# Row operands stored by groups of rows and loaded by quads of heads, and most of two normalisations moved into the last group of each attention layer

## Chip, cores and metric

One core of a Trainium2 chip runs one program. The metric is the device time of one execution in microseconds (us), median of three runs. The engines are TensorE (PE), VectorE (DVE), ScalarE (ACT), GpSimd (POOL) and SyncE (SP), which here only issues DMAs.

## The reference

2048 tokens of width 128, 16 heads of width 8, 8 experts. Two transformer layers follow each other:

```
x = x + attn0(layernorm(x))        # per query: softmax over the best 64 of 1984 keys by an index score, and the last 64 keys
x = x + ffn(layernorm(x)), where ffn(z) is
    z = z + msa(layernorm(z)*ln1_w + ln1_b)      # all 2048 keys, 16 heads
    z = z + moe(layernorm(z)*ln2_w + ln2_b)      # logits = z @ gate_w + gate_b, argmax picks one expert per token
```

The kernel's `y` is the inner `z`: the layer-normalised `x`. So a layernorm (for `y`) is followed at once by the layernorm of its result (for the second attention), and after the second attention comes a layernorm for the router.

## The kernel before

Tokens lie in 16 tiles of 128 and in 4 groups of 512 (`TILES`, `GROUPS`, `TPG` = 4 tiles a group). Each engine has its own program and waits on counted semaphores; what an engine or the SP queue does is done strictly in the order written.

**Prologue of a layer** (`prologue(a)` on PE, ACT, DVE). For each group: DVE normalises 4 tiles (L1067), PE transposes them (L695), PE projects q, k and v, and q and k are split into three bf16 parts each. The last of the parts that a group gets is written by DVE at L1129. Then DVE and PE take a window maximum per query and head (L1144), from which DVE makes the "shifts", in three bf16 parts (ending at L1081, semaphore `s_ms`).

**Row operands.** The scores are a product over 51 rows per head: 48 rows of q or k parts and 3 rows of ones or shifts. These layouts are made through DRAM by the SP queue, in this order in layer 1 (the second layer):

1. `store_parts` (L400): 12 stores of a full [128, 2048] bf16 part (512 KB each), 6 for k and 6 for q, once all four groups are done
2. `load_k` (L415): two loads of 48 partitions that fill all of `KA`, 3 MB in all
3. `load_q` (L437): four loads of 192 KB into `QA` for the first group
4. `store_shifts` (L419, L422): a DMA transpose of the shifts (128 partitions by 768 columns), then 8 small stores
5. `load_q` again (L444): the shift rows into `QA`; with the first two of these, PE can start the scores
6. the experts' weights (16 loads) and the clearing of the sorted tokens' rows

In layer 0 the order is the same up to 4; DVE, before it scans index scores (L1177, L1190), waits for all 12 stores to have landed, because it reuses their source `Mq`. Masks are turned by DMA transposes of their own (L452, 128 by 2048).

**Attention** runs over 4 groups of queries, 4 quads of heads each, 16 steps of 128 keys a quad (`GSTEPS` = 64 steps a group). In a step PE makes 4 units of scores (L840; in layer 0 with the mask, L849), ACT takes exp of 2 units (layer 0) or 3 units (layer 1) at a time (L656), and PE multiplies with the values (L863). DVE copies the outputs once a quad (L1290). Steps 2 to 7 of a group also carry the tail of the group before: transposes (L875, L882), output projection (L888), residual (L1309) and, on DVE, the statistics of its 4 tiles (L1322).

**Behind attention 0** DVE does, for all 16 tiles, serially: statistics of the last group's 4 tiles (L1053), moments (L1056), variance plus epsilon (L1058); POOL raises it to the power -1/2 (L586); four short DVE instructions refine it (L1061 to L1064); 16 tiles are normalised into `y` (L1067; `y` lies over `tie`); then statistics, moments, power and refinement once more for `y`. Only then is the first tile of the next prologue written.

**Behind attention 1** the same is done once for the router, followed by 16 transposes on PE (L977), 4 evictions on ACT (L666), 16 small products (L982, 2 passes each) and the addition of the gate's bias (L1392). POOL adds `y` to `x` meanwhile (L583), ahead of its power (L586) in its own order. Routing, scatter, experts and gather follow; they aren't touched.

Of the kernel before, what the change touches and what calls it, by code (L numbers as in the profile page):

```python
# [7 lines left out]
I32 = mybir.dt.int32  # L8
ALU = mybir.AluOpType
# [3 lines left out]
P = 128  # L13
S = 2048
D = 128
# [42 lines left out]
SHIFT_STORES = 16 * (P // H)  # L58
NONE = TILES // 2

# [44 lines left out]
def build(nc, in_, out):  # L105
    ctx = ExitStack()
    with ctx:
# [159 lines left out]
        s_id0 = sem("identity_zeroed")  # L267
# [22 lines left out]
        s_nq_ps = sem("q_norms_summed")  # L290
# [7 lines left out]
        s_kb_ps = sem("k_norm_spread")  # L298
# [6 lines left out]
        s_ka = sem("k_operand_loaded")  # L305
# [15 lines left out]
        s_zeros = sem("routing_constants_begun")  # L321
        s_rc = sem("routing_constants_then_residuals_ready")
        s_g_ps = sem("gate_scores_ready")
        s_rank_ps = sem("token_ranks_ready")
# [50 lines left out]
        def _(sp):  # L375
# [26 lines left out]
            def load_k(a):  # L402
                sp.wait_ge(s_kd, 16 * SLOTS * (a + 1))
                if a:
                    sp.wait_ge(s_qk, LUNITS)
                else:
                    sp.wait_ge(s_init, 1)
                    for hx in range(2):
                        rows = slice(64 * hx + KQ, 64 * hx + KROWS)
                        sp.dma_start(KA[rows, :, :].rearrange("p j (c n) -> p (j c) n", n=QG),  # L410
                                     key_ones[0:KROWS - KQ, :].unsqueeze(1).to_broadcast(
                                         [KROWS - KQ, PAIRS * S // QG, QG])).then_inc(s_ka, 16)
# [12 lines left out]
            def load_q(G, hh, rows=True, shifts=True):  # L425
# [4 lines left out]
                if rows:  # L430
                    if g == 0 and hh == 0:
                        sp.wait_ge(s_qd, 16 * SLOTS * (a + 1))
# [45 lines left out]

            store_parts(0)
            load_k(0)  # L480
# [16 lines left out]
            load_k(1)  # L497
            for hh in range(PASSES):
                load_q(GROUPS, hh, shifts=False)
# [6 lines left out]
            for hh in range(PASSES):  # L506
                load_q(GROUPS, hh, rows=False)
# [5 lines left out]
            sp.wait_ge(s_zeros, 3)  # L513
# [21 lines left out]
        def _(pool):  # L535
# [21 lines left out]
            for n in range(4):  # L557
                if n == 3:

                    pool.wait_ge(s_qd, 16 * SLOTS * 2)  # L560
                    pool.wait_ge(s_kd, 16 * SLOTS * 2)

                    nc.gpsimd.memset(zeros[:, :], 0.0).then_inc(s_zeros, 1)
                    nc.gpsimd.memset(before[:, :], 1.0).then_inc(s_zeros, 1)
                    nc.gpsimd.memset(earlier[:, :, :], 1.0).then_inc(s_zeros, 1)
                    nc.gpsimd.memset(ones_all[:, :], 1.0).then_inc(s_rc, 1)
                    for i in range(2):
                        nc.gpsimd.memset(sums[:, i, 0:NONE, :], 0.0).then_inc(s_rc, 1)
                    nc.gpsimd.iota(full[:, :].bitcast(I32), pattern=[[P, TILES]], base=0, channel_multiplier=0
                                   ).then_inc(s_rc, 1)  # L570
                    nc.gpsimd.iota(slot[:, :].bitcast(I32), pattern=[[1, SLOT_TILES]], base=0, channel_multiplier=0
                                   ).then_inc(s_rc, 1)
                    pool.wait_ge(s_zeros, 3)

                    nc.gpsimd.affine_select(out=before[:, :], in_=before[:, :], compare_op=ALU.is_ge, fill=0.0,
                                            base=-1, pattern=[[1, P]], channel_multiplier=-1).then_inc(s_rc, 1)

                    nc.gpsimd.affine_select(out=earlier[:, :, :], in_=earlier[:, :, :], compare_op=ALU.is_ge,
                                            fill=0.0, base=-1, pattern=[[1, E], [-1, E]], channel_multiplier=0
                                            ).then_inc(s_rc, 1)  # L580
# [5 lines left out]
                nc.gpsimd.tensor_tensor(rs[:, :], ve[:, :], mhalf[:, :], ALU.pow).then_inc(s_pow, 1)  # L586
                if n == 0:

                    nc.gpsimd.memset(VA[:, :, :, :], 1.0).then_inc(s_ones, 1)
                    pool.wait_ge(s_ones, 1)  # L590

                    pool.wait_ge(s_xg, GROUPS)
                    nc.gpsimd.tensor_tensor(x[:, :, :], x[:, :, :], bo[:, :].unsqueeze(1).to_broadcast([P, TILES, D]),
                                            ALU.add).then_inc(s_ones, 1)
# [14 lines left out]
        def _(act):  # L609
# [54 lines left out]
            for g in range(GROUPS):  # L664
                act.wait_ge(s_xt_ps, 2 * GROUPS + g + 1)
                nc.scalar.activation(xT[:, g * QG:(g + 1) * QG], Sp[:, g, :], ACT.Identity, scale=colb[:, 6:7],  # L666
                                     bias=colb[:, 7:8]).then_inc(s_xT, 1)

# [18 lines left out]
        def _(pe):  # L687
# [10 lines left out]
            def prologue(a):  # L698
# [3 lines left out]
                for g in range(GROUPS):  # L702
# [25 lines left out]
                    for tt in range(TPG):  # L728
                        t = g * TPG + tt
                        last = mm(Po[:, 0, t * H:(t + 1) * H], sqq[:, tt * P:(tt + 1) * P], hmask[:, :],  # L730
                                  start=True, stop=True, skip_group_check=True)
                    last.then_inc(s_nq_ps, 1)
# [92 lines left out]
            def scores(G, s, units=(0, 1, 2, 3)):  # L825
# [3 lines left out]

                if s % (GSTEPS // PASSES) == 0 and units[0] == 0:  # L830
                    pe.wait_ge(s_qa[hq // 2], 64 * (G + 1))
# [89 lines left out]

            def second_layer_groups():
                ahead = 0
                for e in range(LEXPS[1]):
                    for u in range(3 * e, min(3 * e + 3, LUNITS)):
                        G, s = GROUPS + u // GUNITS, u // 4 % GSTEPS
                        scores(G, s, (u % 4,))
                        if u % 4 == 3 and G > GROUPS:
# [11 lines left out]
            def attention(a):  # L940
                pe.wait_ge(s_ka, 32 * (a + 2))
# [32 lines left out]
            for g in range(GROUPS):  # L974
                pe.wait_ge(s_xg, 2 * GROUPS + g + 1)
                for tt in range(TPG):
                    last = nc.tensor.transpose(Sp[:, g, tt * P:(tt + 1) * P], y[:, g * TPG + tt, :], ident[:, :])  # L977
                last.then_inc(s_xt_ps, 1)
# [521 lines left out]
```

## Time and profile before

| | |
|---|---|
| median of 3 runs | 1451.27 us (1449.5 to 1451.54) |
| profiled execution, its own time | 1451.51 us |
| its span, first to last instruction | 1449.4 us |
| mean granted clock of TensorE | 0.910 |
| busy share of the span: PE / ACT / DVE / POOL | 82% / 71% / 35% / 4% |
| first scores of layer 0 / layer 1 | 152.37 / 832.37 us |
| last residual of layer 0 / layer 1 begins | 723.81 / 1321.82 us |

Times in the rows are counted from the span's start. The profiled execution lies 0.24 us above the median, and its time is 2.1 us more than its span. A busy share is an average over stages with different limits, so the rows below are taken stage by stage.

### The profile page before, as it was taken

The numbers are of one execution on the slowest core, as the hardware profiler recorded it, in microseconds if no ns is written. First come the engines' busy times: TensorE is split into PE (matmuls) and PEld (weight loads), VectorE is DVE, ScalarE is ACT, GpSimd is POOL, SyncE is SP. The second block draws the span as 40 slices with busy tenths as digits, with TensorE's granted clock in tenths as the row PEclk, the third lists the DMA queues.
The fourth block names the chain that finished last, engine by engine and source line by source line (L and its number), as shares of the span: only waits on it lengthen the run. The fifth ranks groups of instructions, "written<-read, shape, count | busy, mean of one in ns | idle before, by whom it ended". The sixth has DMA issues, their size and how long they took to land.

```text
span 1449.4 us, 27424 instructions
## 1 busy us (share of the span) xinstructions
PE 1187.5 (82%) x11383; PEld 330.7 (23%) x11384; DVE 502.8 (35%) x2077; ACT 1024.6 (71%) x972; POOL 58.8 (4%) x66
## 2 busy tenths in 40 slices
PE   4742799999999999999836099999999999995192
PEld 2310122222222222222222011121111112113192
DVE  5899287338733872100167000010000001003251
ACT  2300688978897879899622099999999998992051
POOL 2100000000000000000010000000000000002404
PEclk9955799999999999999969589999999999997596
DMA  1482102001210020000005750000000000000212
GB/s 49 175 117 41 29 16 43 17 14 17 43 17 14 16 43 17 14 2 2 1 1 194 107 155 12 1 12 12 1 12 1 12 12 1 1 1 0 73 31 73
DMA packets 72226, 50.70 MB, mean 35 GB/s; under 512 B 40534, under 2 KB 65942, under 8 KB 72086
## 3 DMA queue, kind: packets, MB, share of 16 engines
q1 hardware_dynamic: 71062, 46.68, 14.4%
q0 software_dynamic: 1024, 2.10, 0.5%
q8 instruction: 94, 1.54, 0.4%
q14 instruction: 46, 0.38, 0.1%
HBM read 21.57 MB, written 18.22 MB: 27 GB/s over the span
## 4 chain that ended last, share of the span: by engine, by line
PE 60%; issue 12%; DVE 9%; ACT 9%; DMA 4%; POOL 3%; SPq 2%; POOLq 0%; DVEq 0%; ACTq 0%
PE Po L863 26%; PE SX L840 17%; ACT Pb L656 9%; PE SX L849 6%; PE Po L767 3%; DVE cand L1190 2%; DMA OT<-OT 2%; PE SX L1008 2%; SPq L400 2%; PE Po L1018 1%; PE Po L875 1%; POOL sorted_tokens L599 1%; POOL QA L603 1%; DMA q_rows<-Mq 1%; DVE sw L1177 1%
## 5 line engine op out<-in xcount | busy, mean ns | idle before, releaser
L656 ACT ACTIVATE Pb<-SX 128x1024 f32<-128x1024 f32 (+1 forms) x854 | 958.2, 1207 | 236.0 <-PE SX L849 160.3
L863 PE MATMUL Po<-Pb,VA 128*9 128x512 f32 x4096 | 537.6, 597 | 6.6 <-DVE OT L1290 4.3
L840 PE MATMUL SX<-QA,KA 51*128 51x512 bf16 x2048 | 406.5, 387 | 58.7 <-DMA QA<-shift_rows 33.0
L1290 DVE COPY OT<-Po 128x512 f32<-128x512 f32 x32 | 22.1, 691 | 649.9 <-PE Po L863 649.5
L840 PEld LDWEIGHTS SX<-QA,KA 51*128 51x128 bf16 x2048 | 94.4, 93 | 541.4 <-ACT Pb L656 433.8
L1190 DVE MAX8 cand<-sw 128x8 f32<-128x32 f32 x1024 | 122.7, 196 | 2.2
L849 PE MATMUL SX<-MT,masking 32*32 32x512 bf16 x4096 | 112.9, 388 | 0.8 <-issue 0.8
L863 PEld LDWEIGHTS Po<-Pb,VA 128*9 128x9 f32 x4096 | 61.3, 88 | 173.8 <-issue 161.2
L1177 DVE SCALAR_TENSOR_TENSOR sw<-Po,tie 128x512 f32<-128x512 f32 x48 | 33.2, 691 | 65.7 <-PE Po L767 65.6
L767 PE MATMUL Po<-kiT,qiT 64*128 64x512 f32 x96 | 53.9, 641 | 0.0
L849 PEld LDWEIGHTS SX<-MT,masking 32*32 32x32 bf16 x4096 | 35.5, 88 | 75.0 <-issue 75.0
L767 PE MATMUL SX<-kiT,qiT 64*128 64x512 f32 x32 | 27.6, 972 | 27.2 <-DVE sw L1177 26.7
L673 ACT ACTIVATE attT<-SX,colb 128x128 f32<-128x128 f32 x24 | 10.9, 457 | 45.2 <-PE SX L1000 45.2
L586 POOL TENSOR_TENSOR rs<-ve,mhalf 128x16 f32<-128x16 f32 x4 | 11.7, 2916 | 696.2 <-DVE ve L1058 696.0
L695 PE MATMUL SX<-ident,att 128*128 128x128 f32 x32 | 6.4, 332 | 38.8 <-issue 21.0
L1198 DVE MAX8 top<-cand 128x8 f32<-128x64 f32 (+3 forms) x112 | 36.7, 328 | 3.7
L1203 DVE TENSOR_SCALAR_CACHE_REDUCE Mq<-sw,top 128x2048 bf16<-128x2048 f32 x16 | 37.5, 2346 | 0.6
L1199 DVE MATCH_REPLACE8 cand<-top,cand 128x64 f32<-128x64 f32 (+3 forms) x112 | 34.7, 310 | 0.0
L1000 PE MATMUL SX<-ident,KA 128*128 128x128 f32 x24 | 6.8, 294 | 28.2 <-DMA KA<-sorted_tokens 28.2
L617 ACT ACTIVATE xT<-SX,colb 128x512 f32<-128x512 f32 x4 | 3.1, 772 | 34.4 <-PE SX L695 34.4
L875 PE MATMUL Po<-ident,OT 128*128 128x128 f32 x128 | 21.4, 292 | 6.9 <-DVE att L1296 5.3
L1008 PE MATMUL SX<-attT,KA 128*128 128x128 f32 x192 | 26.8, 285 | 0.3 <-ACT attT L673 0.3
(176 smaller groups left out, 614.2 us busy)
## 6 DMA issues: line engine op xcount, KB each, us to landing
KA<-k_rows SPq DMA_DIRECT2D x4, 1536.0 KB
QA<-q_rows SPq DMA_DIRECT2D x32, 192.0 KB
k_rows<-Ks SPq DMA_DIRECT2D x10, 512.0 KB, 4.8
q_rows<-Qs SPq DMA_DIRECT2D x10, 512.0 KB, 5.1
MT<-in_w SPq DMA_DIRECT2D x16, 256.0 KB, 5.8
sorted_tokens<-Mq SPq DMA_DIRECT2D x1, 1536.0 KB, 10.0
KA<-sorted_tokens SPq DMA_DIRECT2D x4, 384.0 KB, 5.2
sorted_results<-KA SPq DMA_DIRECT2D x4, 384.0 KB, 2.7
```

The lines of the kernel that those rows point to most:

```text
L656: nc.scalar.activation(Pb[:, u % WRING:u % WRING + w, :], SX[:, u % RING:u % RING + w, :], ACT.Exp).then_inc(s_exp, 1)
L767: mm(index_bank(t, c)[:, 0:CHUNK], qiT[:, t * P:(t + 1) * P], kiT[:, c * CHUNK:(c + 1) * CHUNK], start=True, stop=True).then_inc(s_idx_ps, 1)
L840: last = mm(SX[:, u % RING, :], KA[rows, j, kt * P:(kt + 1) * P], QA[rows, j, :], start=True, stop=a == 1, skip_group_check=True)
L849: last = mm(SX[KEY_BLOCK * b:KEY_BLOCK * (b + 1), (4 * m + R) % RING, :], masking[rows, rows], MT[rows, g % 2, BLOCKS * g4 + b, :], start= ...
L863: last = mm(Po[32 * R:32 * R + VW, 0, :], VA[:, BLOCKS * g4 + rr, 4 * hq + R, :], Pb[:, (4 * m + R) % WRING, :], start=(r == 0), stop=(r = ...
L875: last = nc.tensor.transpose(Mi[:, i * P:(i + 1) * P], OT[:, i // 2, i % 2, tt * P:(tt + 1) * P], ident[:, :])
L1008: last = mm(Sp[:, j % 2, c * P:(c + 1) * P], w1s[:, j % 2, c * P:(c + 1) * P], xsT[:, j % 2, :], start=True, stop=True)
L1177: return v.scalar_tensor_tensor(out=sw[:, cols], in0=bank[:, 0:CHUNK], scalar=0.0, in1=tie[:, cols], op0=ALU.max, op1=ALU.add)
L1190: last = v.max(cand[:, 8 * at:8 * at + 8], sw[:, c * CHUNK + n:(c + 1) * CHUNK:CHUNK_STRIPES])
L1198: link(v.max(top8[:, :], best))
L1199: link(v.match_replace(best, top8[:, :], best, TAKEN))
L1203: link(v.tensor_scalar(Mq[:, t % 2, :], sw[:, :], top8[:, 7:8], None, ALU.is_lt, ALU.add, accum_out=masked_keys[:, t:t + 1]))
```

## The change

- `store_parts` stores each part by groups: 48 stores of [128, 512] (128 KB each) instead of 12 of 512 KB, each group's twelve as soon as its parts are ready.
- `load_k` is cut into four quads of heads (two loads of 48 partitions by 2 by 2048 each). Layer 0 loads all four ahead of the shifts, as before. Layer 1 loads only quad 0 and the first half of `QA` ahead of the shifts, and the rest behind the shifts' rows. The rows of ones are loaded at the start of the kernel. PE waits for quad 0, and then, ahead of the second quad's scores, for the other three.
- In the last group of layer 0, DVE computes `y` for tiles 0 to 11 and their second moments; behind the attention only tiles 12 to 15 remain. The second statistics aren't taken from `y` any more: its mean is 0, and its variance is the old variance times the square of the inverse deviation.
- In the last group of layer 1, DVE adds `y` to `x` and normalises tiles 0 to 11, and PE transposes them, and makes their gate scores, in steps 20 to 30 (`GATE_STEPS` 20, 24, 28, with scores two steps later), in the bank `Mi` that the tails use; DVE evicts what ACT evicted. Behind the attention only the last group remains.
- The sum of the q norms has no semaphore of its own any more.

```diff
@@ SP
             def store_parts(a):
-                for part, slots, dram, done in ((Ks, K_PART, kd_[a], s_kd), (Qs, Q_PART, qd[a], s_qd)):
-                    sp.wait_ge(s_ks if part is Ks else s_qs, GROUPS * (a + 1))
-                    for slot in range(SLOTS):
-                        src = part[:, slots[slot], :] if slots[slot] < 2 else Lo[:, int(part is Ks), :]
-                        sp.dma_start(dram[:, slot, :], src).then_inc(done, 16)
+                for g in range(GROUPS):
+                    cols = slice(g * QG, (g + 1) * QG)
+                    for part, slots, dram, ready, done in ((Ks, K_PART, kd_[a], s_ks, s_kd),
+                                                           (Qs, Q_PART, qd[a], s_qs, s_qd)):
+                        sp.wait_ge(ready, GROUPS * a + g + 1)
+                        for slot in range(SLOTS):
+                            src = part[:, slots[slot], cols] if slots[slot] < 2 else Lo[:, int(part is Ks), cols]
+                            sp.dma_start(dram[:, slot, cols], src).then_inc(done, 16)
...
+            def load_k(a, hq):
+                sp.wait_ge(s_kd, ROW_STORES * (a + 1))
                 if a:
-                    sp.wait_ge(s_qk, LUNITS)
...
+                    sp.wait_ge(s_qk, LUNITS - (QUADS - 1 - hq) * (GUNITS // QUADS))
+                js = slice(2 * hq, 2 * hq + 2)
                 rows = kd_[a].rearrange("(j hx d) s n -> hx (d s) j n", hx=2, d=DH)
                 for hx in range(2):
-                    sp.dma_start(KA[64 * hx:64 * hx + KQ, :, :], rows[hx]).then_inc(s_ka, 16)
+                    sp.dma_start(KA[64 * hx:64 * hx + KQ, js, :], rows[hx][:, js, :]).then_inc(s_ka[min(hq, 1)], 16)
...
             store_parts(1)
-            load_k(1)
-            for hh in range(PASSES):
-                load_q(GROUPS, hh, shifts=False)
+            load_k(1, 0)
+            load_q(GROUPS, 0, shifts=False)
             store_shifts(1)
...
-            for hh in range(PASSES):
-                load_q(GROUPS, hh, rows=False)
+            load_q(GROUPS, 0, rows=False)
+            load_k(1, 1)
+            load_q(GROUPS, 1)
+            for hq in range(2, QUADS):
+                load_k(1, hq)
@@ POOL
+            guess(1, 0, EARLY)          # EARLY = 12: the power, for columns first to last of 16
+            guess(2, 0, EARLY)
+            guess(3, EARLY, TILES)
+            guess(4, EARLY, TILES)
...
-                    pool.wait_ge(s_res, 2 * GROUPS)
-                    nc.gpsimd.tensor_tensor(x[:, :, :], x[:, :, :], y[:, :, :], ALU.add).then_inc(s_rc, 1)
...
+            guess(5, 0, EARLY)
+            guess(6, EARLY, TILES)
@@ PE
+            def gate_transpose(g):
+                pe.wait_ge(s_xg, 2 * GROUPS + g + 1)
...
+                for tt in range(TPG):
+                    last = nc.tensor.transpose(Mi[:, tt * P:(tt + 1) * P], y[:, g * TPG + tt, :], ident[:, :])
+                last.then_inc(s_xt_ps, 1)
+
+            def gate_scores(g):
+                pe.wait_ge(s_xT, 2 * GROUPS + g + 1)
+                for tt in range(TPG):
+                    t = g * TPG + tt
+                    last = mm(Mi[:, tt * E:(tt + 1) * E], xT[:, t * P:(t + 1) * P], gw[:, :], start=True, stop=True)
+                last.then_inc(s_g_ps, 1)
@@ DVE
+            def moments_of_normalised(first, last):
+                part = slice(first, last)
+                link(v.tensor_tensor(rt[:, part], rs[:, part], rs[:, part], ALU.mult))
+                link(v.tensor_tensor(mv[:, part, 1], mv[:, part, 1], rt[:, part], ALU.mult))
+                link(v.memset(mv[:, part, 0], 0.0))
+
+            def second_layer_input(n, first, last):
+                moments(first, last)                 # bn_aggr of each tile
+                inverse_deviations(n, first, last)   # variance + eps, POOL's power, four refining instructions
+                for t in range(first, last):
+                    done = normalise(y[:, t, :], x, t)
+                link(done)
+                moments_of_normalised(first, last)
+                inverse_deviations(n + 1, first, last)
+
+            def router_input(n, first, last):
+                moments(first, last)
+                inverse_deviations(n, first, last, lambda: add_residual(first, last))   # x += y while POOL works
+                for t in range(first, last):
+                    done = normalise(y[:, t, :], y, t)
+                    if t % TPG == TPG - 1:
+                        done.then_inc(s_xg, 1)
...
+                    if g == GROUPS - 1:
+                        if a == 0:
+                            second_layer_input(1, 0, EARLY)
+                        else:
...
+                            router_input(5, 0, EARLY)
...
             attention(0)
             dve.wait_ge(s_res, GROUPS)
-            statistics(x, 1, TILES - TPG)
-            for t in range(TILES):
-                last = normalise(y[:, t, :], x, t)
-            link(last)
-            statistics(y, 2)
+            statistics(x, EARLY)
+            second_layer_input(3, EARLY, TILES)
             prologue(1, y)
...
-            statistics(y, 3, TILES - TPG)
...
+            statistics(y, EARLY)
+            router_input(6, EARLY, TILES)
+            router_turned(GROUPS - 1)
+            router_scores(GROUPS - 1)
```

## Rows read from the trace of the kernel before

**Rows 1.** The chain that ended last, by time: start us, us, what.
```profile
724.51 20.30 issue
...
796.85 26.89 DMA OT<-OT
828.23 2.02 DMA shift_rows<-OT
830.62 1.62 DMA QA<-shift_rows
832.37 1.06 PE SX L840 x4
...
1322.59 4.50 POOL x L583
```

**Rows 2.** The timeline between attention 0 and the next prologue.
```profile
724.53 0.87 DVE L1053 BATCH_NORM_STATS2 st<-x 128x6 f32<-128x128 f32 x4
725.44 1.17 DVE L1056 BATCH_NORM_AGGREGATE mv<-st 128x2 f32<-128x6 f32 x16
...
726.89 2.92 POOL L586 TENSOR_TENSOR rs<-ve,mhalf 128x16 f32<-128x16 f32 x1 [681.88 <-DVE ve L1058]
729.91 0.18 DVE L1061 TENSOR_TENSOR rt<-rs 128x16 f32<-128x16 f32 x1 [3.10 <-POOL rs L586]
...
730.75 4.19 DVE L1067 TENSOR_SCALAR tie<-x,mv,rs 128x128 f32<-128x128 f32 x16
...
744.80 1.09 PE L695 MATMUL SX<-ident,att 128*128 128x128 f32 x4 [21.03 <-issue]
```

**Rows 3.** The timeline of the SP queue (issues only).
```profile
3.47 0.43 SPq L391 DMA_DIRECT2D w_k<-in_wkT  x1
...
776.04 0.83 SPq L400 DMA_DIRECT2D k_rows<-Ks  x2
...
777.74 3.66 SPq L400 DMA_DIRECT2D k_rows<-Ks  x3
```

**Rows 4.** Stretches; granted clock, DMA's share and its GB/s stand last.
```profile
778.00:792.00 14.00, 12.99 (x46) 4.16 (x46) 9.20 (x14) 0.00 (x0) 0.00 (x0) 0.81 1.02 402
792.00:820.00 28.00, 1.38 (x5) 0.29 (x4) 6.57 (x17) 0.00 (x0) 1.60 (x10) 0.59 1.07 153
```

**Rows 5.** DMA issues by kind; the last number is the median to landing, us.
```profile
MT<-Mq SPq DMA_TRANSPOSE x16, 4.3
```

**Rows 6.** DVE's timeline in both prologues; in brackets its idle time.
```profile
31.16 0.67 DVE L1129 TENSOR_TENSOR Mq<-Pb,Ks 128x512 bf16<-128x512 f32 x1
...
41.69 3.88 DVE L1110 TENSOR_TENSOR Pb<-Pb,Qs 128x512 f32<-128x512 f32 x1
...
71.57 0.69 DVE L1177 SCALAR_TENSOR_TENSOR sw<-SX,tie 128x512 f32<-128x512 f32 x1 [1.53 <-DMA q_rows<-Mq]
...
755.93 0.67 DVE L1129 TENSOR_TENSOR Mq<-Pb,Ks 128x512 bf16<-128x512 f32 x1
...
795.46 0.42 DVE L1081 TENSOR_TENSOR OT<-ok,OT 128x256 bf16<-128x256 f32 x1
```

**Rows 7.** The timeline behind attention 1.
```profile
1336.21 3.73 PE L982 MATMUL SX<-gw,xT 128*128 128x8 f32 x32
...
1340.04 0.29 DVE L1392 TENSOR_TENSOR Mq<-SX,gb 128x128 f32<-128x128 f32 x1 [4.63 <-PE SX L982]
```

**Rows 8.** Stretches of layer 1 without and with a tail: PE, PEld, DVE, ACT busy.
```profile
932.00:942.00 10.00, 9.52 (x69) 1.48 (x65) 0.00 (x0) 10.00 (x9) 0.00 (x0) 1.00 0.00 0
952.00:972.00 20.00, 18.95 (x136) 5.62 (x136) 5.14 (x15) 16.63 (x13) 0.00 (x0) 1.00 0.07 13
```

**Rows 9.** The timeline of attention: tail transposes, and two copies of a quad's outputs.
```profile
621.56 0.69 DVE L1290 COPY OT<-Po 128x512 f32<-128x512 f32 x1 [17.83 <-PE Po L863]
...
867.08 0.69 DVE L1290 COPY OT<-Po 128x512 f32<-128x512 f32 x1 [67.25 <-PE Po L863]
...
955.99 0.66 PE L875 MATMUL Po<-ident,OT 128*128 128x128 f32 x4
```

More of the change, by code:

```diff
@@ L58 @@
 SHIFT_STORES = 16 * (P // H)
+ROW_STORES = 16 * SLOTS * GROUPS
 NONE = TILES // 2
+EARLY = TILES - TPG
+GATE_STEPS = tuple(20 + 4 * g for g in range(GROUPS - 1))
 MASK = 2.0 ** 117
@@ L477, in careful @@
                     sp.wait_ge(c.md, 16 * (i + 1))
+            load_key_ones()
             store_parts(0)
-            load_k(0)
+            for hq in range(QUADS):
+                load_k(0, hq)
             store_shifts(0)
@@ new lines, in _ @@
+            for i in range(2):
+                nc.gpsimd.memset(sums[:, i, 0:NONE, :], 0.0).then_inc(s_rc, 1)
+            nc.gpsimd.iota(full[:, :].bitcast(I32), pattern=[[P, TILES]], base=0, channel_multiplier=0
+                           ).then_inc(s_rc, 1)
+            nc.gpsimd.iota(slot[:, :].bitcast(I32), pattern=[[1, SLOT_TILES]], base=0, channel_multiplier=0
+                           ).then_inc(s_rc, 1)
+            pool.wait_ge(s_id0, 7)
+            nc.gpsimd.affine_select(out=before[:, :], in_=before[:, :], compare_op=ALU.is_ge, fill=0.0,
+                                    base=-1, pattern=[[1, P]], channel_multiplier=-1).then_inc(s_rc, 1)
@@ L663, in _ @@
             attention(1)
[L664 to L667, printed above, removed]
             def scale_tile(j):
@@ L973, in _ @@
             pe.wait_ge(s_exp, FIRST_EXP[2])
[L974 to L978, printed above, removed]
-            for g in range(GROUPS):
-                pe.wait_ge(s_xT, 2 * GROUPS + g + 1)
-                for t in range(g * TPG, (g + 1) * TPG):
-                    last = mm(X[:, 1, t * E:(t + 1) * E], xT[:, t * P:(t + 1) * P], gw[:, :], start=True, stop=True)
-            last.then_inc(s_g_ps, 1)
+            gate_transpose(GROUPS - 1)
+            gate_scores(GROUPS - 1)
             pe.wait_ge(s_place, 1)
@@ L1046, in _, with statistics @@
             link = chain(s_chain)
-            def statistics(src, n, first=0):
+            def statistics(src, first=0, loaded=True):
                 for t in range(first, TILES):
-                    if n == 0 and t % TPG == 0:
+                    if not loaded and t % TPG == 0:
                         dve.wait_ge(s_x[t // TPG], 16)
@@ L1054, in statistics, with moments, inverse_deviations @@
                 link(last)
-                for t in range(TILES):
-                    last = v.bn_aggr(mv[:, t, :], st[:, t, :])
-                link(last)
-                v.tensor_scalar(ve[:, :], mv[:, :, 1], EPS, None, ALU.add).then_inc(s_var, 1)
+            def moments(first, last):
+                for t in range(first, last):
+                    done = v.bn_aggr(mv[:, t, :], st[:, t, :])
+                link(done)
+            def inverse_deviations(n, first, last, meanwhile=None):
+                part = slice(first, last)
+                v.tensor_scalar(ve[:, part], mv[:, part, 1], EPS, None, ALU.add).then_inc(s_var, 1)
+                if meanwhile:
+                    meanwhile()
@@ L1348, in _ @@
             dve.wait_ge(s_init, 1)
-            statistics(x, 0)
+            statistics(x, loaded=False)
+            moments(0, TILES)
+            inverse_deviations(0, 0, TILES)
             dve.wait_ge(s_const, 2 + COPIES)
```

144 lines of the change are left out of this document (77 added, 67 removed).

## The prediction, made before the changed kernel was run

> **What bounds the kernel now.** I read the summary of the chain that ended last first: PE holds 60% of it, in the two attention stages. The change touches neither's inner loop, so what matters is the rest of the chain, read in order of time. It has four places that the change reaches.
>
> In layer 0's prologue DVE is done at 70.04 us and stands 1.53 us until the row stores have landed [rows 6]. Between the layers the chain shows 20.30 us without any PE work [rows 1]; the timeline there is a single file of DVE and POOL instructions [rows 2]. Ahead of layer 1's scores the chain holds one transfer, the DMA transpose of the shifts, for 26.89 us [rows 1]; DVE had its source ready at 795.88 (795.46 + 0.42) [rows 6], and the scores start at 832.37 [rows 1]. The stretches say what that transpose stands behind: the DMA engines are at full share all the way to 820, at 402 GB/s while the stores run and at 153 GB/s while `KA` and `QA` are loaded [rows 4]. `KA` is 3.15 MB and the four pieces of `QA` 0.79 MB; with the transpose's own bytes that is the 28 us times 153 GB/s of the second stretch. Behind attention 1, 17.7 us pass from 1322.59 to the end of the gate's bias at 1340.33 [rows 1, 7].
>
> **Layer 0's stores (A).** DVE waits for 12 stores, 6.3 MB, all issued after the last group. At 402 GB/s [rows 4] they take 15.6 us and 2 to land, so they began near 54 us. In the changed kernel three quarters of the bytes leave during the prologue, whose first parts are ready at 31.8 (31.16 + 0.67 [rows 6]). A [128, 512] part of 128 KB needs about 0.42 us of issue (0.83 for two of today's first stores [rows 3], 0.43 for a 64 KB load [rows 3]), so twelve need some 5.5 us with the gaps. The last twelve, issued from 54 on, land near 62, before 70.04. DVE then waits for nothing: **-1.5 us**, no more, as the tile scans behind it are DVE's own serial work up to the first scores. The reverse bound is under the rivals.
>
> **Between the layers (C).** Each piece for 4 tiles instead of 16: statistics of 4 tiles 0.91 as before; moments 4 x 0.073 = 0.30; epsilon and the way to POOL 0.28; the power p, and 0.10 back; four refining instructions 0.84 (729.91 to 730.75); normalising 4 tiles, 4 x 0.26 = 1.05, and 0.05; three short instructions for the new moments 3 x 0.21 = 0.63; then again 0.28, p, 0.10, 0.94; and the first four tiles for the transpose 1.20 [rows 2]. The sum is 6.7 + 2p. The power isn't shown at 4 columns. At 16 it takes 2.92 [rows 2]. If it goes by columns, p = 0.73; if it is all fixed cost, p = 2.92. The other POOL instruction in the rows, the addition of 2048 columns in 4.50 us [rows 1], is a plain case of time by columns, so I take 0.73. That gives 8.1 against 20.3: **-12.2 us** (-7.8 with the fixed cost).
>
> What moved into the last group, for 12 tiles: moments 0.9, twice the power (2.2) and its way (0.4), twice 0.84, normalising 3.1, 0.6 of short ones, in all near 10 us, 12 if the power is all fixed. It begins when DVE's tail work is done, and DVE is idle then for 17.83 us until the next quad's copy [rows 9]. It is hidden; without that cover it would delay a copy, and PE's next quad, by its whole length.
>
> **Ahead of layer 1's scores (D).** The groups' stores start at 756.6 (755.93 + 0.67 [rows 6]), and the fourth group's are ready at 776.04 [rows 3], so a group comes every 6.5 us; twelve issues take 5.5, so no backlog. The last twelve are issued by 781.7 and landed by 783.8. `KA` quad 0 and half of `QA` are 0.79 + 0.39 = 1.18 MB; at 153 GB/s [rows 4] 7.7 us, so done by 791.5, 4.4 us before the shifts are ready at 795.88. Nothing is then ahead of the transpose. A free one, of a mask, takes 4.3 us for 2048 columns [rows 5]; this has 768. I take 4.3; going by columns, but not under the 2.02 us of any small DMA here [rows 1], gives 2.0. From the transpose's landing at 823.74 to the scores 8.63 us pass (eight stores, then the shift rows) [rows 1], unchanged, as PE waits for the same first two loads. So the scores start at 795.9 + 4.3 + 8.6 = 808.8: **-23.5 us** (-22.5 to -25.8). Behind them on SP now stand six loads of `KA` and two of `QA` with their shift rows, 2.75 MB, 18 us, done near 829; the experts' weights follow, and the next `QA` load is not needed before the group's half. PE needs quad 1 after 34.7 us (832.37 to 867.08 [rows 1, 9]), at 843.5, so 14 us are to spare.
>
> **Behind attention 1 (E).** Statistics 0.91, moments 0.30, epsilon 0.28; then DVE adds 512 columns (0.69, as its copies of that size [rows 9]) while POOL should work. Both read SBUF with two operands, and when POOL added in the prologue a DVE instruction of 0.67 us took 3.88 [rows 6], so I put the power behind the addition: 0.69 + 0.73 + 0.10. Refining 0.84; four tiles 1.05 and 0.20; four transposes after an idle time 1.09 [rows 2]; eviction 0.74 and 0.05; eight passes of the gate's product, 8/32 of 3.73 = 0.93 [rows 7], and 0.10; bias 0.2; two small conversions that were hidden before 0.4. That is 8.6 against 17.7 (10.8 with the fixed power): **-9.2 us** (-7.0). POOL's 4.50 us addition [rows 1], which held the power back, goes.
>
> **The gate's work inside layer 1's last group (F).** Three times four transposes at 0.66 [rows 9] and eight passes at 0.12 [rows 7]: 4.8 us of PE. A stretch without a tail has ACT busy 10.0 of 10 and PE 9.52 [rows 8], so PE has hardly room. A tail's 28 matmuls cost ACT 20 - 16.63 = 3.4 us [rows 8], 0.12 each; 36 at that price are 4.3. Spread over ten steps, a part hides in PE's 5%: I take **+4.0 us** (0 if all hides, 4.8 if nothing). DVE's part, 12 tiles' power, addition and normalising, near 9 us, has the same kind of cover as above.
>
> The removed semaphore and the ones loaded early cost nothing: neither was waited for last.
>
> **Sum.** -1.5 - 12.2 - 23.5 - 9.2 + 4.0 = -42.4. Against the profiled execution's own 1451.5, which is 0.24 above the median, that is 1409.1; against the median, **1408.9 us**.
>
> **Rivals.**
>
> *The smaller stores move slower (chance 0.09).* Nothing shows the rate of 128 KB stores. The nearest rates are 402 GB/s of the 512 KB ones and 153 of the loads [rows 4]; 64 KB in 0.43 us are 152 too. A group is 1.57 MB. It costs nothing down to 213 GB/s (7.4 us a group, done by 786.2 + 2 + 7.7). At 153, a group takes 10.3 and all four 41.1: layer 0 is landed at 31.8 + 41.1 + 2 = 74.9 (3.4 later than now instead of 1.5 earlier), layer 1's scores start at 756.6 + 41.1 + 7.7 + 12.9 = 818.3. Gain 28: 1423. For it: each store is a quarter in size. Against it: `KA`'s rows of 4 KB are as long as the stores', so it isn't the length of a piece that makes 153 of 402; the stores read 128 partitions and the loads write 48, and it looks like a matter of partitions, and the new stores keep 128.
> The Trainium skill, page "SBUF — State Buffer", section on the DMA port swizzle, says that a DMA's bandwidth depends on how many of 16 ports its partitions reach, and that partitions 0 to 63 reach 8; the two rates agree in kind, and by it the stores keep theirs. The same page's section on the setup-cost knee speaks against this change: it gives 138 GB/s for transfers of 64 KiB and 224 for 256 KiB. By that rule the sum's gain would lie between 42 us (at 224) and 19 us (at 138), so 1409 to 1432.
>
> *The 26.89 us are the transpose's own (0.07).* Layer 0's took 22.4. Then D shrinks to 1.0 us: 1431. For it: it is the one transfer with this shape. Against: DMA moves at full share throughout, and a mask's transpose, 2.7 times as large, takes 4.3 [rows 5].
>
> *An issue costs the same whatever its size (0.03), the other side.* Nine of today's twelve stores took 1.22 us each (3.66 for three [rows 3]). If 48 did, layer 0's would be landed at 31.8 + 58.6 + 2 = 92.4, 20.8 later than now, and layer 1's scores would start at 756.6 + 58.6 + 7.7 + 12.9 = 835.8, 3.4 later. With C, E and F at -17.4 that is +6.8: 1458. It decides from 1.15 us an issue on. Against: the first ones took 0.42, and 512 KB in 1.22 us is just the queue waiting at 402 GB/s or so.
>
> *The quads behind the shifts come too late (0.03).* Below about 85 GB/s PE stands at the second quad; at 70 GB/s some 6 us: 1415.
>
> **How the numbers follow.** The forecast's case has 0.72: its ends are 1402.6 (transpose 2.0, gate's work hidden) and 1417.3 (power all fixed, gate's work in full, transpose a microsecond longer). The rest, 0.06, is something unseen. The range 1401 to 1424 takes in this case, the late quads and the slower stores at 153 GB/s; outside are the transpose's own time, the issue cost and most of the unseen. What a measurement here can tell from no change is 0.2%, 3 us; faster 0.95, same 0.02, slower 0.03.
>
> **What would show it.** Each step by one row of the trace after: DVE's index scan without a wait for `q_rows` (A); the power at 4 columns near 0.7 and a gap on PE between the layers near 8 (C); twelve stores issued in 5.5 us, the shifts' transpose landed about 4 us after its issue, and layer 1's first scores 13 us after DVE's last shift part instead of 36.5 (D); bias 8.6 us after the last residual (E); ACT's busy share in steps 20 to 30 of the last group (F). I am wrong if stores are still landing when the shifts are ready, or if the transpose takes 20 us with an empty queue.

## The result, and the profile after

The changed kernel takes 1413.82 us (median of 4 runs, 1411.89 to 1414.31) against 1451.4 us of the kernel before on the same chip (4 runs, 1449.5 to 1454.35): a ratio of 0.9736, 95% interval 0.9722 to 0.9751. It is 37.6 us faster; 42.4 were forecast. The two profiled executions differ by 37.1 us in span (1449.4 to 1412.3), and since every stretch between two landmarks can be read in both, that difference can be cut up without a remainder:

| stretch | before | after | difference | forecast |
|---|---|---|---|---|
| start to the first scores of layer 0 (A) | 152.37 | 151.01 | -1.36 | -1.5 |
| attention 0 and its tail | 572.13 | 573.06 | +0.93 | 0 |
| gap between the layers (C) | 20.30 | 8.67 | -11.63 | -12.2 |
| prologue 1 | 51.08 | 50.11 | -0.97 | 0 |
| shifts ready to first scores (D) | 36.49 | 13.57 | -22.92 | -23.5 |
| first quad of layer 1 | 34.71 | 35.70 | +0.99 | 0 |
| quads between, and the tail | 426.65 | 426.56 | -0.09 | 0 |
| second quad of the last group (F) | 28.78 | 33.00 | +4.22 | +4.0 |
| last residual to the first routing reduction (E) | 17.86 | 9.57 | -8.29 | -9.2 |
| routing to the end | 109.03 | 111.05 | +2.02 | 0 |

The chain that ended last (start us, us, what), in the two places where rows 1 show it waiting:

```profile
724.08 8.66 issue
...
782.87 2.76 DMA OT<-OT
...
788.88 1.07 SPq L429
790.63 3.64 DMA shift_rows<-OT
794.65 1.63 DMA QA<-shift_rows
796.42 1.06 PE SX L850 x4
```

The gap of 20.30 us is one of 8.66, and the transfer of 26.89 us is one of 2.76. What stands behind the transpose has grown, though: the shift rows' last store lands 3.64 us after its issue, where rows 1 have 2.02.

The timeline between the layers, which answers to rows 2:

```profile
725.01 0.38 DVE L1082 BATCH_NORM_AGGREGATE mv<-st 128x2 f32<-128x6 f32 x4
...
725.67 1.01 POOL L571 TENSOR_TENSOR rs<-ve,mhalf 128x4 f32<-128x4 f32 x1 [112.23 <-DVE ve L1088]
...
727.58 1.12 DVE L1142 TENSOR_SCALAR tie<-x,mv,rs 128x128 f32<-128x128 f32 x4
...
729.50 1.01 POOL L571 TENSOR_TENSOR rs<-ve,mhalf 128x4 f32<-128x4 f32 x1 [2.83 <-DVE ve L1088]
...
732.74 1.09 PE L704 MATMUL SX<-ident,att 128*128 128x128 f32 x4 [9.40 <-issue]
```

The same single file of DVE and POOL, with a quarter of the tiles. A power of 4 columns takes 1.01 us.

SP's issues of the last group's stores, of the loads behind them and of the shifts' transpose (against rows 3):

```profile
763.41 0.91 SPq L405 DMA_DIRECT2D k_rows<-Ks  x2
764.37 0.45 SPq L405 DMA_DIRECT2D k_rows<-Mq  x1
764.86 1.44 SPq L405 DMA_DIRECT2D k_rows<-Ks  x3
766.34 2.41 SPq L405 DMA_DIRECT2D q_rows<-Qs  x5
768.80 0.45 SPq L405 DMA_DIRECT2D q_rows<-Mq  x1
769.35 0.88 SPq L422 DMA_DIRECT2D KA<-k_rows  x2
...
782.87 1.24 SPq L426 DMA_TRANSPOSE OT<-OT  x1
```

Twelve stores of 128 KB leave in 5.84 us (763.41 to 769.25), 0.49 each; the groups start at 744.00, 750.81, 757.62 and 763.41, so no group waits for the one before. It is close for the last: the third group's stores leave until 763.34, 0.07 us ahead of it. `KA`'s first quad is issued at 769.35, 13.5 us ahead of the transpose. The stretches (granted clock, DMA's share and its GB/s last) say that this was enough, against rows 4:

```profile
763.00:769.00 6.00, 3.59 (x9) 1.63 (x11) 3.25 (x7) 0.00 (x0) 0.00 (x0) 0.52 0.81 268
...
769.00:778.00 9.00, 8.46 (x33) 2.42 (x32) 7.23 (x12) 0.00 (x0) 1.45 (x10) 0.94 0.88 169
778.00:782.00 4.00, 2.10 (x9) 0.52 (x7) 3.43 (x7) 0.00 (x0) 0.00 (x0) 1.00 0.00 0
```

From 778 on nothing moves, 4.9 us before the shifts are ready. In layer 0, DVE's index scan starts without a wait in brackets, where rows 6 have 1.53 us:

```profile
70.36 0.69 DVE L1252 SCALAR_TENSOR_TENSOR sw<-SX,tie 128x512 f32<-128x512 f32 x1
```

In the last group of layer 0, the normalising of 12 tiles takes 11.6 us of DVE (602.75 to 614.33), and the quad's copy behind it still waits for PE, for 6.26 us where rows 9 have 17.83:

```profile
620.60 0.69 DVE L1365 COPY OT<-Po 128x512 f32<-128x512 f32 x1 [6.26 <-PE Po L873]
```

That group's quads stay as long as they were: 34.81, 31.06, 31.12 and 29.40 us, before 34.76, 31.15, 31.14 and 29.43. So this work is hidden.

Behind attention 1 (rows 7), from the epsilon to the bias:

```profile
1293.11 0.69 DVE L1117 TENSOR_TENSOR x<-x,tie 128x512 f32<-128x512 f32 x1
1293.28 1.38 POOL L571 TENSOR_TENSOR rs<-ve,mhalf 128x4 f32<-128x4 f32 x1 [114.21 <-DVE ve L1088]
...
1298.95 1.88 PE L946 MATMUL Po<-gw,xT 128*128 128x8 f32 x8 [0.91 <-DVE xT L1131]
1300.86 0.19 DVE L1137 TENSOR_TENSOR Mq<-Po,gb 128x32 f32<-128x32 f32 x1 [1.97 <-PE Po L946]
```

And DVE's copies of quad 0 and quad 1 in layer 1's last group, 33.00 us apart; before, all quads without a tail were 28.78 apart (a copy and its 28.09 us of idle time):

```profile
1190.78 0.69 DVE L1365 COPY OT<-Po 128x512 f32<-128x512 f32 x1 [7.59 <-PE Po L873]
...
1223.78 0.69 DVE L1365 COPY OT<-Po 128x512 f32<-128x512 f32 x1 [4.82 <-PE Po L873]
```

The 7.59 us of idle time before the first of them are what is left of DVE's cover after the normalising of 12 tiles.

### The profile page after: what moved, and what is told of

Read it like the earlier page. It is cut to its first block, busy times and chain, and to the rows that moved or that the text cites. A ratio compares the mean times of both kernels' runs of the same rounds, so it can differ in the third digit from the quotient of the medians.

```text
span 1412.3 us, 27517 instructions
## 1 busy us (share of the span) xinstructions
PE 1188.8 (84%) x11383; PEld 331.3 (23%) x11384; DVE 506.0 (36%) x2075; ACT 1022.7 (72%) x968; POOL 57.1 (4%) x68
## 4 chain that ended last, share of the span: by engine, by line
PE 60%; issue 17%; DVE 10%; ACT 7%; POOL 3%; DMA 2%; SPq 0%; POOLq 0%; DVEq 0%; ACTq 0%
PE Po L873 25%; PE SX L850 16%; ACT Pb L670 7%; PE SX L859 7%; PE Po L775 3%; DVE cand L1265 3%; PE SX L1031 2%; PE Po L1041 2%; PE Po L885 1%; PE SX L758 1%; POOL sorted_tokens L613 1%; POOL QA L617 1%; DVE sw L1252 1%; DVE cand L1274 1%; DVE top L1273 1%
## 5 line engine op out<-in xcount | busy, mean ns | idle before, releaser
L571 POOL TENSOR_TENSOR rs<-ve,mhalf 128x12 f32<-128x12 f32 (+2 forms) x7 | 14.6, 2084 | 1200.6 <-DVE ve L1088 1200.6
L1370 DVE RECIPROCAL rec<-Po 128x16 f32<-128x16 f32 x32 | 8.2, 258 | 51.2 <-PE Po L885 51.2
## 6 DMA issues: line engine op xcount, KB each, us to landing
sorted_tokens<-Mq SPq DMA_DIRECT2D x1, 1536.0 KB, 11.3
```

## The experiments

Three sets of runs, each on a chip of its own: e1 to e4 ran beside a kernel before of 1450.68 us, e5 to e8 beside one of 1451.13, e9 and e10 beside one of 1449.89. The first question is how much of D belongs to the stores and how much to the order and the cut of the loads; the second, what C, E and F are made of; the third, what the clock does to the stages that nobody touched.

**e1: all row operands of layer 1 ahead of the shifts, stores still spread.**

```diff
             store_parts(1)
-            load_k(1, 0)
-            load_q(GROUPS, 0, shifts=False)
+            for hq in range(QUADS):
+                load_k(1, hq)
+            for hh in range(PASSES):
+                load_q(GROUPS, hh, shifts=False)
             store_shifts(1)
```

> The changed kernel, with layer 1's load order put back: all of KA and QA ahead of the shifts' transpose; the stores stay by groups. If the queue ahead of the transpose is what cost the time, 3.15 + 0.79 MB leave from 769.4 us on at about 155 GB/s, so until 795; the transpose lands near 799 instead of 785.6, and the time is 12 to 14 us longer than the changed kernel's 1413.8 (1426 to 1428). If the earlier stores alone did it and the order is indifferent, 1414.

Measured: 1419.05 us (1418.15 to 1420.01), ratio 0.978 (0.9764 to 0.9796). D is 20.51 us, 6.9 more than with the change whole, and far less than expected: the loads moved at 180 GB/s and more, not at 153. Even with all loads ahead of the transpose, the spread stores and the loads in quarters had together taken 16.0 us of D's 22.9. Which of the two made the loads quicker this run can't say; e9 can.

**e2: twelve whole stores behind the last group, the new order of loads kept.**

```diff
-ROW_STORES = 16 * SLOTS * GROUPS
+ROW_STORES = 16 * SLOTS
...
-                for g in range(GROUPS):
-                    cols = slice(g * QG, (g + 1) * QG)
...
-                            sp.dma_start(dram[:, slot, cols], src).then_inc(done, 16)
+                            sp.dma_start(dram[:, slot, :], src).then_inc(done, 16)
```

> The changed kernel with twelve whole stores of 512 KB behind the last group, as before; the load order stays changed. If the order is the greater part: stores land near 781 instead of 770.6, quad 0 and half of QA end near 788, the transpose lands near 791 instead of 785.6: 5 to 6 us, and 1.2 in layer 0, so 1420 to 1421. If the spread stores were the greater part of the 23 us, 1435 or more.

Measured: 1415.21 us (1414.35 to 1415.94), 0.9754 (0.9738 to 0.977). D is 15.62 us, and layer 0's scan waits again, 2.06 us. The stretches of its trace:

```profile
770.00:778.00 8.00, 7.99 (x30) 2.11 (x28) 6.42 (x10) 0.00 (x0) 0.00 (x0) 0.90 1.02 405
778.00:786.00 8.00, 3.80 (x15) 0.94 (x13) 7.11 (x15) 0.00 (x0) 1.46 (x10) 0.95 1.03 278
```

and of its chain:

```profile
784.81 5.46 DMA OT<-OT
...
795.92 2.03 DMA shift_rows<-OT
```

The whole stores move at 405 GB/s, the small ones at 268 with the engines at 0.81 share: a large store makes better use of the engines, a small one starts earlier. D is only 2.05 us more than with the change whole, where the expectation had 5 to 6. With the loads behind the shifts only 1.18 MB follow the stores, and the transpose still lands 5.5 us after its issue, not 27: 2.7 more than with the change whole, of which the last store of the shifts, 2.03 instead of 3.64, gives 1.6 back; the rest, 1.0, lies in when SP's issues start and how long they take. So either half of the change, with the loads cut into quarters, removes most of D: 36.5 with nothing changed, 20.5 with the spread stores, 15.6 with the new order, 13.6 with both. They overlap and can't be added.

**e9: as e1, but `KA` loaded whole, by two DMAs of 1.5 MB; e10: e1 once more beside it.** Run last, to settle what e1 had left: is the rate of a load a matter of how it is cut?

```diff
-                js = slice(2 * hq, 2 * hq + 2)
+                js = slice(0, 2 * QUADS)
...
-            for hq in range(QUADS):
-                load_k(1, hq)
+            load_k(1, 0)
```

> The kernel of e1 (stores spread over the groups, all row operands of a layer loaded ahead of the shifts, both layers) with KA loaded by one DMA per half (1.5 MB each) where e1 has four of 393 KB per half; QA as in e1. Theory (the way the loads are cut makes their rate): KA crosses at the 135 to 153 GB/s that the two whole loads had in the kernel before and not at e1's 181 to 192, so its 3.1 MB take 20.5 to 23 us instead of 16 to 17, layer 1's transpose lands 4 to 7 us later than e1's 793.2, the time from the shifts to the first scores is 25 to 27 us (e1: 20.5), the whole about 1425 us. Rival (the rate was low only because stores and loads shared the engines): with the stores spread the whole loads run at e1's rate too, the shifts wait 20.5 us as in e1, the whole is e1's 1419 us within 2.

> The kernel of e1 once more, on the same chip as e9, so that the two differ by the cut of the KA loads alone. Every theory: 1418 to 1420 us, 20 to 21 us from the shifts to layer 1's first scores; a difference from e1 above 1 us would be the scatter of this measurement.

Measured: e9 1423.11 us (1421.84 to 1424.41), 0.9812 (0.9796 to 0.9828); e10 1418.94 us (1418.76 to 1420.16), 0.9789 (0.9773 to 0.9805). The stretch of loads and the chain, first of e9:

```profile
772.00:796.00 24.00, 7.65 (x30) 1.98 (x28) 12.13 (x25) 0.00 (x0) 0.00 (x0) 0.73 1.04 136
```

```profile
782.32 17.65 DMA OT<-OT
804.51 2.03 DMA shift_rows<-OT
```

and of e10:

```profile
772.00:788.00 16.00, 7.85 (x32) 2.08 (x29) 12.36 (x25) 0.00 (x0) 0.00 (x0) 0.86 1.03 181
```

```profile
782.72 10.70 DMA OT<-OT
...
798.65 2.03 DMA shift_rows<-OT
```

The same bytes to the same partitions, 48 a load, with the stores gone in both, run at 136 GB/s as two DMAs and at 181 as eight, and both fill the engines' time. The theory of the cut holds (D is 26.38 and 20.14 us, 25 to 27 and 20 to 21 expected). Along this order D now has a sum: 36.5 before; 26.4 with the stores spread; 20.1 with `KA` cut into quads; 13.6 with the loads behind the shifts.

**e3: all 16 tiles normalised behind attention 0.**

```diff
-                            second_layer_input(1, 0, EARLY)
+                            pass
...
-            second_layer_input(3, EARLY, TILES)
+            second_layer_input(1, 0, TILES)
```

> The changed kernel with all 16 tiles of the layer boundary normalised behind attention 0 again, still without the second statistics. By the prediction's prices, with the power's measured 1.01 us at 4 and 2.92 at 16 columns: 12 moments 0.9, 12 normalisations 3.1, twice 1.9 for the power, so +7.8 us: 1421.6. If the work inside the last group were not hidden, part of this would come back, and the time would be under 1420; if the power were the whole gain, under 1418.

Measured: 1417.05 us (1416.18 to 1418.78), 0.977 (0.9753 to 0.9786). Its chain:

```profile
722.43 16.44 issue
```

The gap is 7.78 us longer. It still is 3.85 short of the 20.30 before: that is the second set of statistics, which the change dropped. The whole shows only 3.2 of the gap's 7.8 us, and the expectation had named a time under 1420 as a sign that the work inside the last group is not hidden. The stretches say otherwise: with and without that work the last group's quads are equally long (34.81, 31.06, 31.12 and 29.41 us here), and no time comes back there. What is shorter lies elsewhere: the prologue took 48.81 us instead of 50.11, attention 0 with its tail 571.89 instead of 573.06, the first quad of layer 1 34.03 instead of 35.70. In each of them the clock rose earlier or fell later (its instants stand under "Put at nothing").

**e4: the gate's three early groups behind attention 1.**

```diff
-                        if u % 4 == 3 and G == 2 * GROUPS - 1:
-                            if s in GATE_STEPS:
-                                gate_transpose(GATE_STEPS.index(s))
...
-            gate_transpose(GROUPS - 1)
-            gate_scores(GROUPS - 1)
+            for g in range(GROUPS):
+                gate_transpose(g)
+                gate_scores(g)
```

> The changed kernel with the gate's transposes and products of groups 0 to 2 moved from steps 20 to 30 to behind attention 1 (their tiles are still normalised early). If these 36 matmuls are what made the quad of the last group 4.2 us longer, that quad falls back from 33.0 to 28.8 us, while the end gets three serial turns of transposes 1.1, eviction 0.9, products 1.9 and bias 0.2, some 12.5 us: +8 us, 1422. If the 4.2 us came from DVE's work in the last group, the quad stays at 33.0 and the time is 1426.

Measured: 1417.76 us (1415.94 to 1419.73), 0.9769 (0.9753 to 0.9785). E is 20.84 us, 11.27 more; less the 4.22 us of F that is 7.1, near the 8 expected, while the whole time rose by 3.9 (its profiled execution by 5.7, with a first quad of layer 1 that is 1.7 us shorter). The quad's copies of its trace:

```profile
1190.09 0.69 DVE L1361 COPY OT<-Po 128x512 f32<-128x512 f32 x1 [7.59 <-PE Po L873]
1218.87 0.69 DVE L1361 COPY OT<-Po 128x512 f32<-128x512 f32 x1 [28.09 <-PE Po L873]
```

28.78 us again: the 36 matmuls are the whole of F. The 12 tiles' normalising, which stayed in the group, costs nothing. In the stretch from 1192 to 1212 ACT is busy 19.81 us without the gate's matmuls and 17.96 with them, PE 19.09 and 19.56: with them PE sets the pace. Three times (0.66 + 1.06) are 5.16 us of PE work, of which 4.2 show.

**e5: the gate's matmuls by single tiles, one transpose or product a step.**

```diff
-GATE_STEPS = tuple(20 + 4 * g for g in range(GROUPS - 1))
+GATE_STEPS = tuple(18 + 12 * g for g in range(GROUPS - 1))
...
+                            for gg, first in enumerate(GATE_STEPS):
+                                if 0 <= s - first < TPG:
+                                    gate_transpose(gg, [s - first])
+                                if 0 <= s - first - 6 < TPG:
+                                    gate_scores(gg, [s - first - 6])
```

> The changed kernel with the gate's 36 matmuls spread: one tile's transpose or product per step, groups begun at steps 18, 30 and 42 instead of blocks of four at 20 to 30. If PE's 5% of room is used where a block is small enough, the 4.2 us that they cost shrink to 1 to 2 us, and the time falls by 2 to 3 us. If PE is simply the bound there and every matmul adds its length, the 4.2 us stay.

Measured: 1411.57 us (1408.63 to 1412.16), 0.9717 (0.9693 to 0.9742). The last group's quads take 30.95, 30.64 and 28.43 us where they are 28.78, 28.78 and 27.83 without such work: 2.17 + 1.86 + 0.60 = 4.6, not less than 4.2. Spreading finds no slack; the matmuls add nearly their length (4.6 of 5.16 us) wherever they stand.

**e6: 26 products of no use ahead of layer 1's scores**, between the flag and the attention, to have the clock up when the scores begin.

```diff
+            def keep_busy(n):
+                for i in range(n):
+                    mm(Sp[:, i % 4, :], masking[:, :], Ks[:, 0, 0:QG], start=True, stop=True)
...
+            keep_busy(26)
             attention(1)
```

> The changed kernel with 26 added bf16 products of 512 columns on PE between the last check of the prologue and layer 1's first scores; their results are overwritten. TensorE's granted clock is at its lower level for 7.5 to 11.2 us after the first scores in the profiles so far, and the first quad takes 34.0 to 35.7 us, where later ones take 28.8. If that is the clock, it is at its upper level when the scores start and the quad takes some 30 us: 4 to 5 us faster than the changed kernel. If the first quad is long because the pipeline fills and DMA is busy, no change.

Measured: 1413.08 us (1410.61 to 1414.32), 0.9727 (0.9703 to 0.9751). Stretches of its trace:

```profile
792.00:798.00 6.00, 6.00 (x17) 2.20 (x16) 0.00 (x0) 0.00 (x0) 0.00 (x0) 0.55 0.40 82
798.00:804.00 6.00, 3.94 (x22) 1.17 (x20) 0.00 (x0) 3.37 (x3) 0.00 (x0) 1.00 1.08 183
804.00:807.00 3.00, 3.00 (x16) 0.37 (x19) 0.00 (x0) 2.31 (x3) 0.00 (x0) 0.53 1.05 175
```

The clock rose from 1.2 to 2.4 GHz under the useless products, and fell again, from 804.2 to 807.6, once the scores had begun, while PE waited for ACT part of the time. The products began only at 791.71, behind 5.41 us in which PE issued nothing, and held PE until 799.99, so the scores started 3.6 us later than they could; the first quad took 33.54 us. Nothing was won.

**e7: e5, e6 and 36 such products ahead of layer 0.**

```diff
             pe.wait_ge(s_idx, 4 * TPG)
+            keep_busy(24)
             transpose_comparison(0)
             care_for(0)
+            keep_busy(12)
             attention(0)
```

> e5 and e6 together, and PE kept busy too ahead of layer 0's first scores (24 products ahead of the last comparison and 12 behind it). If the clock explains both starts, 2 to 3 us from the spread gate, 4 to 5 from layer 1's start and 3 to 8 from layer 0's, whose stage is bound by PE: 1398 to 1405. If not, 1411.

Measured: 1414.42 us (1411.35 to 1416.52), 0.9738 (0.9712 to 0.9765). Layer 1 does as in e6 (its first quad takes 33.54 us again). Layer 0's scores start 4.1 us later from its scan, and attention 0 up to its last copy is 3.4 us shorter than e8's (557.85). Here the clock, up since 154.5, stayed up when the scores began at 154.55:

```profile
151.00:160.00 9.00, 7.33 (x77) 2.08 (x75) 0.00 (x0) 4.35 (x5) 0.00 (x0) 0.80 0.11 20
160.00:170.00 10.00, 10.00 (x144) 2.24 (x140) 0.00 (x0) 9.97 (x11) 0.00 (x0) 1.00 0.01 2
```

The filler took a little more than the clock gave back.

**e8: the changed kernel once more**, beside e5 to e7.

> The changed kernel itself once more, on the chip of this call. If the 2.0 us that its profile was longer behind the router, and the 1.0 us of its first quad, belong to the change, this profile has them again (111 and 35.7 us); if they are scatter between executions, the last stretch is between 109 and 111 and the quad between 34.0 and 35.7.

Measured: 1410.95 us (1408.74 to 1412.23), 0.9714 (0.9691 to 0.9738), the lowest median of all. Against its own kernel before that is 40.2 us, where the first comparison gave 37.6. No version beats the change as it stands. The stretches behind the first scores of layer 1 (796.42 there, 795.15 here), first of the changed kernel, then of e8, show where two executions of one program differ:

```profile
797.00:801.00 4.00, 2.61 (x11) 0.26 (x6) 0.00 (x0) 3.54 (x3) 0.00 (x0) 0.50 1.03 166
801.00:805.00 4.00, 4.00 (x20) 0.38 (x19) 0.00 (x0) 2.78 (x3) 0.00 (x0) 0.50 1.13 192
805.00:809.00 4.00, 4.00 (x27) 0.49 (x20) 0.00 (x0) 2.24 (x3) 0.00 (x0) 0.67 1.04 185
```

```profile
797.00:801.00 4.00, 2.99 (x14) 0.39 (x14) 0.00 (x0) 4.00 (x4) 0.00 (x0) 0.50 1.03 156
801.00:805.00 4.00, 4.00 (x30) 0.47 (x22) 0.00 (x0) 2.78 (x3) 0.00 (x0) 0.80 1.08 187
805.00:809.00 4.00, 3.97 (x31) 0.68 (x28) 0.00 (x0) 3.94 (x4) 0.00 (x0) 1.00 1.03 168
```

With the clock up 11.2 us after the first scores the first quad takes 35.70 us, with 7.5 us 34.00. e1 and e10, one kernel too, have 35.64 with 11.1 and 34.25 with 8.1, and the kernel before has 34.71 with 9.0. In all ten traces without filler the quad is the longer, the later the clock rises.

## Why the prediction held, and where its terms were off

The mechanism was right: five steps with their signs, D as the largest, and the place of each on the chain. Of the 4.8 us that the gain fell short, the steps account for 2.4 (their forecasts add up to -42.4, the measured ones to -40.0), stretches that were put at nothing for 2.9; that is 0.5 too much, because the profiled executions are 37.1 us apart and the medians 37.6. Step by step:

- **A, -1.5, measured -1.36.** The wait is gone, and the tile scans behind it did not shrink (80.80 us from the scan to the scores before, 80.5 to 80.7 in the changed kernel and in all runs but e7), as the step said. DVE itself was ready 0.3 us later than before, so the scan starts 1.2 us earlier.
- **C, -12.2, measured -11.63.** The miss is the power. It was put at 0.73 us for 4 columns, by columns alone; it is 1.01, twice. With 2.28 for 12 columns and 2.92 for 16 [rows 2] it is about 0.4 us and 0.16 a column, so neither bound (0.73, 2.92) but near the lower one. 6.7 + 2 x 1.01 = 8.7 is the gap measured. e3 shows the price of the 12 tiles, 7.8 us, and rows 2 with it that of the second statistics, 3.9.
- **D, -23.5, measured -22.92.** Two terms were off and nearly cancelled. The transpose was taken at 4.3 us, like a mask's; it takes 2.76, between the bounds. And the 8.6 us behind it were called unchanged; they are 10.8. The last shift store lands after 3.64 us instead of 2.02, and the eight of them take 0.5 us longer to issue. That D came out within 0.6 us of the forecast is in part luck. In the five traces where nothing moved for some us ahead of the shifts and the chain shows this store (the changed kernel, e3, e4, e5, e8) it took 3.3 to 3.6; in the five where loads ran right up to the transpose (the kernel before, e1, e2, e9, e10), 2.03 or 2.02. What makes it was not tried. The premise that the stores have no backlog held with 0.49 us a store against 0.46 assumed, though the last group came after 5.8 us, not 6.5, and the margin was 0.07 us.
- **E, -9.2, measured -8.29.** The mis-sized term is the gate's product: 8 passes were priced at 0.93 us from a run of 32 [rows 7], over which the granted clock is 0.93 in the stretch from 1336 to 1340, but here four transposes and eight passes standing alone stand at 1.2 GHz (0.50 in the stretch from 1296 to 1301), and the passes take 1.88. The power was to stand behind the addition; they overlap, and the power is stretched from 1.01 to 1.38, so the pair takes 1.55 us, against 1.52 forecast.
- **F, +4.0, measured +4.22.** The price by ACT's loss beside a tail's matmuls, 0.12 us each, was right (36 at 0.117). The reason given for going below it, that a part hides in PE's 5%, is not borne out beyond what that price already has in it: e5 spread them and lost 4.6. The step's bound for nothing hidden, 4.8, was a little low: a group's transposes and passes take 0.66 and 1.06 us, 5.16 for three.
- **Put at nothing.** The first quad of layer 1 (+0.99) goes with the clock, which rose 9.0 us after the first scores before and 11.2 after. So does attention 0 with its tail (+0.93): its first quad is 0.8 us longer, with the clock up after 11.5 us instead of 9.8, and its tail 0.7, with the clock down 8.6 us before the residual's end instead of 6.0; in e8 the same program's tail takes 10.97. And so does prologue 1 (-0.97): the clock rose 7.8 us after its first transpose before and 6.6 after; in e3 it rose after 4.8, and the prologue took 48.81. Two executions of one kernel differ by 1.4 to 1.7 us in the first quad of layer 1 and by up to 0.8 in attention 0. What sets the instant of the rise was not tried. "Routing to the end" is +2.02, but over all the profiled kernels here it lies between 108.96 and 111.05, with one transfer, `sorted_results`, landing in 2.75 us mostly and in 3.80 in the changed kernel's profiled execution. e5 and e6, which carry the change, have 108.96 and 109.01, as the kernel before has 109.03, so nothing shows it to be the change's.

**The rivals.** That smaller stores move slower was half true: 268 GB/s against 405, but above the 213 at which it begins to cost. The Trainium skill, page "SBUF — State Buffer", section on the setup-cost knee, gives 138 GB/s for transfers of 64 KiB and 224 for 256 KiB; a queue of 128 KB stores back to back lay above both here, and of the gains that the prediction estimated from it, 19 to 42 us, the measured 37.6 is near the upper end. The rival's own price, 1423, left out the 2 us of landing that its bound of 213 has in it. The transpose's own time is 2.76 us, an issue 0.49 against the 1.15 at which D would be used up (by the same 7.4 us a group it would begin to cost at 0.62), and PE waited for no quad: the quads between take 28.78 us as before.

**A premise that the runs corrected.** The prediction took the loads' 153 GB/s for a matter of the 48 partitions that they write. e9 and e10 write the same partitions at 136 and at 181. The section on the port swizzle of that page of the Trainium skill ties a DMA's bandwidth to the ports its partitions reach; that may cap both, but here it does not set the difference. In the prediction this did no harm, as the early 1.18 MB had time to spare at either rate.

## What to carry to other kernels

A transfer that takes ten times its own length is a queue: list what is ahead of it, and send the bytes early, in the order of need, and cut finer where one DMA carries them all; here, in the order stores, cut, order of loads, the three gave 10.1, 6.2 and 6.6 us. Matmuls put into a stage in which PE has 5% to spare cost nearly their length wherever they are placed (4.2 and 4.6 of 5.2 us), but left behind the stage these cost more than twice that (11.3), with their latencies and at half the clock. Price what stands alone from rows that stand alone, not from a dense run, and do not explain 1 to 2 us in a stage nobody touched before the kernel has been profiled twice.

## What the runs showed of the hardware

- Loads of the same bytes to the same partitions: 136 GB/s as two DMAs of 1.5 MB, 181 as eight of 393 KB, both with the DMA engines' time full (1.03 and 1.04 of it). Whether the size, the number in flight or the alternation between the two halves of the partitions makes it was not told apart.
- Stores of 128 KB follow each other every 0.49 us from one queue, 268 GB/s with the DMA engines at 0.81 of their time: they were not full, and the queue was issuing without a pause.
- POOL's power costs 1.01, 2.28 and 2.92 us for 4, 12 and 16 columns, and more beside a two-operand addition of DVE: 1.38 for 4 columns, 3.70 for 12.
- A DMA transpose of [128, 768] takes 2.76 us with nothing ahead of it, and 5.5, 10.7 and 17.7 behind loads.
- In e6 the clock, once at 2.4 GHz, fell back to 1.2 for 3.4 us (804.2 to 807.6) when the useful work behind the filler kept PE waiting for ACT in part. In e7 it did the same in layer 1, but in layer 0 it stayed up into the scores. So filler carried the clock into one stage and not into the other, and won nothing in either.
